# Cross-attention shift rows written by VectorE instead of by a transfer, alternating key and query rows, and a new order of the stages, in a decoder layer on eight cores

## The chip, the cores and the metric

The kernel runs on all 8 NeuronCores of one Trainium2 chip. The batch of 32 sequences is split evenly, 4 to a core (called batches below), and the cores don't talk to each other. The metric is the device time of one launch in microseconds, taken from the slowest core; lower is better. Engine names: PE is TensorE, DVE is VectorE, ACT is ScalarE, POOL is GpSimd, and SP is SyncE, which here only issues transfers.

## The reference, cut to what matters

One decoder layer, in fp32, with three residual blocks. `x` is 32 x 100 x 256 and the context is 32 x 361 x 256.

```
x = x + self_attention(layernorm(x))             # 16 heads of 16, RoPE, causal
x = x + cross_attention(layernorm(x), context)   # 16 heads of 16, 361 keys, biases
xn, sn = rmsnorm(x), rmsnorm(slot_embeds)        # then a soft mixture: 8 experts x 128 slots
logits = einsum("bnd,esd->bnes", xn, sn)
dispatch, combine = softmax(logits, tokens), softmax(logits, all slots)
slots = einsum("bnd,bnes->besd", xn, dispatch)
eo = gelu(slots @ w1 + b1) @ w2 + b2             # 256 -> 1024 -> 256 per expert
x = x + einsum("bmd,bnm->bnd", eo, combine)

# cross_attention, per head:
scores = (q @ k.T) / 4;  weights = softmax(scores);  out = weights @ v
```

## The kernel before

Every fp32 product is made of three passes over operands that are split in a rounded part (`_hi`) and the rest (`_lo`): hi by hi, hi by lo and lo by hi. A function `attention_and_routing` does both attentions and the routing logits, in the first 190 us; `experts` does the mixture in the other 219 us. The two are divided by a wait of the engines on each other, and the change touches the first alone.

Inside `attention_and_routing` each engine runs its own list of stages. The lists come from `stages`: time is cut in steps numbered -2 to 11, each stage has a lag in steps and a place between 0 and 1, and in every step the stages stand sorted by their place. The places come from four strings (`sa` self-attention, `cx` keys and values of the context, `xa` cross-attention, `rt` routing), plus small numbers written out by hand. Nothing else sets the order; semaphores hold each stage until its inputs are there, and each engine works its list strictly in turn. Step b (0 to 3) holds self-attention's queries, keys and scores of batch b; the keys and values of the context of batch b (`project_k`, `project_v`) stand in the same step. Cross-attention of batch b has its first scores in step 4 + b and its second pass in step 5 + b. So steps 5, 6 and 7 hold two cross passes each, and step 8 holds the last second pass alone.

Cross-attention goes over the scores twice. First pass: `c_scores` forms q.k for each head, and `c_find_max` (DVE) takes each row's maximum. `c_transpose_max` (PE) turns the maxima to rows, and `c_make_shift` (DVE) spreads them to 16 rows. Second pass: `c_scores_t` forms k.q with 112 contraction rows. 96 of them are the three passes of two heads (32 rows of hi, lo, hi each); the last 16 subtract the maximum in the same matmul: on the key side they hold a fixed 0/1 pattern ("pairs", filled once by POOL and copied by `place_pairs`), and on the query side the shift rows. Keys and queries come to these stacks by transfers from SP, 20 a batch: `place_k` (12 of 32 rows) and `c_place_q` (8 of 32 rows); the query's low part is placed by POOL. The shift rows are a 21st, `place_shift`: DVE writes 16 x 200 to `c_shift` and SP copies them eight times over into rows 96 to 111. `c_scores_t` of key block 0 waits for all of these.

`round_k` (ACT, L1251) writes the rounded keys to one buffer, and waits with the keys of batch b until `c_k_placed` has reached `PLACED[b - 1]`, that is until the transfers that read the buffer for batch b - 1, and those that bring the pairs in step 0, have landed. `spare_products` (PE, L554) are four products whose result nobody reads; they stand ahead of `c_scores` of head 0 and of `c_scores_t` of unit 0, for every batch but the first. At the end of steps 4 to 7 `round_slots` (ACT) and `leave_slots` (DVE, L1108) split one quarter of the slot table, whose transposed form lies in the PSUM tile `p_x` that `c_transpose_max` writes as well. Other names: `project_qk`, `rotate`, `sum_q` and `sum_k` form the rotated queries and keys of self-attention (tiles `q_rot`, `k_rot`); `leave_context` splits the context; `s_normalise` and `c_normalise` write `s_xn`; `bias_q` (DVE, L1043) adds the bias to the cross query, which `c_transpose_q` transposes; `s_find_max` writes `s_nmax`.

## Time and profile before

| | us |
|---|---|
| median of 3 timed runs | 411.26 |
| lowest and highest of the 3 | 410.63, 426.94 |
| profiled execution, its own time | 411.06 |
| its span, slowest core (core 4) | 409.3 |
| the other cores' spans | 405.8 to 409.2 |
| PE busy in the span | 370.7 (91%) |
| DVE, ACT, POOL busy | 263.4 (64%), 219.7 (54%), 126.7 (31%) |
| mean granted PE clock by core | 0.961 to 0.974 |

The page gives one profiled execution on its slowest core. An engine's share of busy time is an average over two very different halves, so it says little by itself. The view by stretches cuts the span at the starts of the steps, which are read off PE's timeline. In the timeline each line has the start, the duration, engine, line of the code, operation and tiles, and in square brackets the time that the engine stood idle just before, with what ended that idle time. In the view by stretches the clock column is the share of full speed that TensorE was granted: 1.00 is 2.4 GHz, and a stretch at the lower of its two levels, 1.2 GHz, reads near 0.5.

### The profile page before, as it was taken

The numbers are of one execution on the slowest core, as the hardware profiler recorded it, in microseconds if no ns is written. First come the engines' busy times: TensorE is split into PE (matmuls) and PEld (weight loads), VectorE is DVE, ScalarE is ACT, GpSimd is POOL, SyncE is SP. The second block draws the span as 40 slices with busy tenths as digits, with TensorE's granted clock in tenths as the row PEclk, the third lists the DMA queues.
The fourth block names the chain that finished last, engine by engine and source line by source line (L and its number), as shares of the span: only waits on it lengthen the run. The fifth ranks groups of instructions, "written<-read, shape, count | busy, mean of one in ns | idle before, by whom it ended". The sixth has DMA issues, their size and how long they took to land.

```text
span 409.3 us, 7335 instructions; the slowest of 8 cores (405.8 to 409.3 us)
## 1 busy us (share of the span) xinstructions
PE 370.7 (91%) x2728; PEld 318.4 (78%) x2728; DVE 263.4 (64%) x513; ACT 219.7 (54%) x410; POOL 126.7 (31%) x160
## 2 busy tenths in 40 slices
...
GB/s 183 191 166 130 110 114 182 78 123 61 102 99 31 51 2 12 82 23 117 102 83 46 91 105 115 1 117 102 102 36 83 109 110 2 117 105 2 0 2 40
DMA packets 17980, 34.04 MB, mean 83 GB/s; under 512 B 8144, under 2 KB 12472, under 8 KB 15768
## 3 DMA queue, kind: packets, MB, share of 16 engines
...
q0 software_dynamic: 512, 0.82, 0.9%
q8 instruction: 22, 0.36, 0.4%
...
HBM read 23.63 MB, written 0.41 MB: 59 GB/s over the span
## 4 chain that ended last, share of the span: by engine, by line
PE 52%; DVE 1%; issue 1%
PE ex_p_e L1641 22%; PE ex_p_h L1626 22%; PE ex_p_c L1657 3%; PE ex_p_l L1589 2%; PE ex_p_x L1607 2%; PE ex_p_l L1607 2%; PE ex_p_l L1597 1%; DVE ex_slots_lo L1716 0%; DVE ex_y L1752 0%; PE ex_p_c L1651 0%; DVE x_all L1759 0%; DVE ex_eo L1748 0%; DVE ex_inv L1757 0%; DVE ex_eo L1762 0%; DVE w_store L1739 0%
## 5 line engine op out<-in xcount | busy, mean ns | idle before, releaser
L1626 PE MATMUL ex_p_h<-ex_slots_hi,w_store 128*128 128x512 f32 x256 | 79.7, 392 | 0.0
L1641 PE MATMUL ex_p_e<-ex_w_hi,ex_h_hi 128*128 128x256 f32 x256 | 72.5, 283 | 0.0
L1641 PE MATMUL ex_p_e<-ex_w_hi,ex_h_lo 128*128 128x256 f32 x256 | 71.9, 281 | 0.0
L1641 PE MATMUL ex_p_e<-ex_w_lo,ex_h_hi 128*128 128x256 f32 x256 | 71.9, 281 | 0.0
L1724 DVE TENSOR_TENSOR ex_h_lo<-ex_h,ex_h_hi 128x512 fp32r<-128x512 f32 x64 | 43.3, 697 | 21.6 <-ACT ex_h_hi L1833 21.6
L1832 ACT ACTIVATE ex_h<-ex_p_h,b 128x512 f32<-128x512 f32 x64 | 44.2, 690 | 19.7 <-PE ex_p_h L1626 14.3
L1626 PEld LDWEIGHTS ex_p_h<-ex_slots_hi,w_store 128*128 128x128 f32 x256 | 47.5, 188 | 9.2
L1626 PE MATMUL ex_p_h<-ex_slots_lo,w_store 128*128 128x512 f32 x128 | 49.9, 390 | 0.0
L1641 PEld LDWEIGHTS ex_p_e<-ex_w_hi,ex_h_hi 128*128 128x128 f32 x256 | 48.3, 189 | 0.3
L1641 PEld LDWEIGHTS ex_p_e<-ex_w_hi,ex_h_lo 128*128 128x128 f32 x256 | 48.3, 189 | 0.3
L1641 PEld LDWEIGHTS ex_p_e<-ex_w_lo,ex_h_hi 128*128 128x128 f32 x256 | 48.3, 189 | 0.0
L1833 ACT ACTIVATE ex_h_hi<-ex_p_h,b 128x512 fp32r<-128x512 f32 x64 | 43.6, 682 | 0.0
L1863 POOL CAST ex_combine_hi<-ex_combine 128x400 fp32r<-128x400 f32 x8 | 4.1, 518 | 113.4 <-ACT ex_combine L1817 113.4
L1060 DVE TENSOR_REDUCE k_rot<-p_s 100x1 f32<-100x361 f32 x64 | 32.2, 526 | 10.8 <-PE p_s L765 6.7
L1872 POOL CAST ex_eo_hi<-ex_eo 128x258 fp32r<-128x258 f32 x30 | 27.7, 923 | 26.6 <-DVE ex_eo L1748 26.6
L1748 DVE TENSOR_TENSOR ex_eo<-ex_p_e,b 128x256 f32<-128x256 f32 x32 | 13.6, 425 | 30.5 <-PE ex_p_e L1641 30.5
L1286 ACT ACTIVATE eT<-p_e 120x400 f32<-120x400 f32 (+1 forms) x48 | 22.5, 504 | 18.1 <-PE p_e L781 17.7
L1626 PEld LDWEIGHTS ex_p_h<-ex_slots_lo,w_store 128*128 128x128 f32 x128 | 24.0, 188 | 5.5
L1874 POOL TENSOR_TENSOR ex_eo_lo<-ex_eo,ex_eo_hi 128x258 fp32r<-128x258 f32 x30 | 24.1, 805 | 2.4
L1739 DVE TENSOR_TENSOR w_store<-w_raw,w_store 128x2048 fp32r<-128x2048 f32 x8 | 21.7, 2709 | 0.0
L1823 ACT ACTIVATE ex_slots_hi<-ex_p_x,gamma_col 128x512 fp32r<-128x512 f32 x8 | 5.5, 687 | 26.8 <-PE ex_p_x L1607 26.8
L1832 ACT ACT_TABLE_LOAD x8 | 10.3, 1283 | 17.8 <-PE ex_p_e L1641 17.8
...
## 6 DMA issues: line engine op xcount, KB each, us to landing
...
```

The source lines that it names most:

```text
L1060: dve.tensor_reduce(c_nmax[:, h:h + 1], p_s[h % 2][0:S, 0:SC], X, ALU.max, negate=True).then_inc(c_max_ready, 1)
L1286: act.activation(eT[0:nk, u % ER].rearrange("k h q -> k (h q)"), p_e[u % 2][0:nk, 0:HP * S], ACT.Exp).then_inc(c_e_ready, 1)
L1607: mm = pe.matmul(to[:, b * P:(b + 1) * P], xn_tokens[:, b, c * P:(c + 1) * P], dispatchT[:, b, :], start=True, stop=True)
L1626: mm = pe.matmul(p_h[m % 3][:, 0:R], w[:, c, cols], a[:, c, :], start=n == 0, stop=n == 3 * DC - 1)
L1641: mm = pe.matmul(p_e[b % 2][:, 0:D], a[:, m, rows], w[:, m, :], start=m == 0 and n == 0, stop=m == HC - 1 and n == 2)
L1724: dve.tensor_tensor(h_lo[:, m, :], h[:, (HC * e + m) % 3, :], h_hi[:, m, :].bitcast(F32), ALU.subtract).then_inc(h_split, 1)
L1739: dve.tensor_tensor(first["w1_lo"][:], w1_raw[:].rearrange("p a b -> p (a b)"), first["w1_hi"][:].bitcast(F32), ALU.subtract).then_inc(w1_ ...
L1748: dve.tensor_tensor(eo[:, b, 0:D], p_e[b % 2][:, 0:D], b2[:, e % 2, :], ALU.add).then_inc(e_ready, 1)
L1832: act.activation(h[:, (HC * e + m) % 3, :], p_h[m % 3][:, 0:R], ACT.Gelu, bias=b1[:, e, m:m + 1]).then_inc(h_ready, 1)
L1833: act.activation(h_hi[:, m, :], p_h[m % 3][:, 0:R], ACT.Gelu, bias=b1[:, e, m:m + 1]).then_inc(h_ready, 1)
L1872: pool.tensor_copy(eo_hi[:, b, :], eo[:, b, :]).then_inc(eo_split, 1)
L1874: pool.tensor_tensor(eo_lo[:, b, :], eo[:, b, :], eo_hi[:, b, :].bitcast(F32), ALU.subtract).then_inc(eo_split, 1)
```

## The change

Five things, all in `attention_and_routing`:

- **Shift rows.** `place_shift` is gone. `c_make_shift` now has two halves; each reads the transposed maxima from PSUM and writes 16 rows x 800 elements straight into the query stack (four head pairs). `c_scores_t` waits for the first half at unit 0 and for the second at unit 6. The maxima lie in columns 96 to 111 of `c_nmax`, so that their transposed form is on the partitions that are written.
- **Alternating rows.** Hi and lo rows of keys lie in one tile `c_k`, and a stack holds hi and lo alternately, so that one transfer fills 64 rows. `c_place_q` issues 4 transfers for 8, `place_k` 8 for 12.
- **Semaphores.** The pairs count on `pairs_placed` and no longer on `c_k_placed`; `PLACED` becomes 8 a batch. The masks count on `x_in[2]`. The last pairs are copied from the stack of batch 1.
- **Spare products** stay, four as before, with another operand of the same size (`xw_hi["q"]`).
- **Order.** All strings but `cx`, and most of the numbers, are new, on all engines.

```diff
-        PLACED = [16 * n for n in (16, 28, 40, 54)]
+        PLACED = [16 * n for n in (8, 16, 24, 32)]
...
-        sa = places("v q max k back st0 o xn st1 mx0 qk st2 pv0 out mx1 pv2 pv1 st3 mx2 pv3 mx3")
+        sa = places("v q max k back st0 st1 xn o pv0 mx0 pv1 st2 out mx1 st3 pv2 qk mx2 mx3 pv3")
...
-                for kind in range(2):
-                    for m in range(P // KH):
-                        sp.dma_start(qp(b)[KH * kind:KH * kind + KH, 2 * m:2 * m + 2, :].bitcast(F32),
-                                     c_q_hi[KH * m:KH * m + KH].rearrange("p g i s -> p g (i s)").bitcast(F32)).then_inc(c_q_hi_placed[b % 2], 16)
-
-            def place_shift(b):
-                sp.wait_ge(c_shift_ready, b + 1)
-                sp.dma_start(qp(b)[3 * KH:SK].bitcast(F32), c_shift.bitcast(F32).unsqueeze(1).broadcast_to([H, PAIRS, 2 * S])).then_inc(c_q_hi_placed[b % 2], 16)
+                for m in range(P // KH):
+                    sp.dma_start(qp(b)[0:2 * KH, 2 * m:2 * m + 2, :].bitcast(F32),
+                                 c_q_hi[KH * m:KH * m + KH].rearrange("p g i s -> p (g i s)").bitcast(F32).unsqueeze(1).broadcast_to([KH, 2, KG * 2 * S])).then_inc(c_q_hi_placed[b % 2], 16)
...
-                    sp.dma_start(kp(b, j, HALF)[3 * KH:SK].bitcast(F32), kp(0, j, HALF)[3 * KH:SK].bitcast(F32)).then_inc(c_k_placed, 16)
+                    sp.dma_start(kp(b, j, HALF)[3 * KH:SK].bitcast(F32), kp(1 if b == B - 1 else 0, j, HALF)[3 * KH:SK].bitcast(F32)).then_inc(pairs_placed, 16)
...
-                for kind, t in enumerate((c_k_hi, c_k_lo, c_k_hi)):
-                    for m in range(P // KH):
-                        sp.dma_start(kp(b, 2 * m, 2)[KH * kind:KH * kind + KH].bitcast(F32),
-                                     t[KH * m:KH * m + KH].bitcast(F32)).then_inc(c_k_placed, 16)
+                for m in range(P // KH):
+                    sp.dma_start(kp(b, 2 * m, 2)[0:2 * KH].bitcast(F32),
+                                 c_k[KH * m:KH * m + KH].bitcast(F32)).then_inc(c_k_placed, 16)
+                for m in range(P // KH):
+                    sp.dma_start(kp(b, 2 * m, 2)[2 * KH:3 * KH].bitcast(F32),
+                                 c_k_hi[KH * m:KH * m + KH].bitcast(F32)).then_inc(c_k_placed, 16)
...
-                if u == 0:
-                    pe.wait_ge(c_q_hi_placed[b % 2], on_hi(b, 9))
+                if u == 0 and b:
+                    pe.wait_ge(pairs_placed, (4 if b + 1 < B else 6) * 16)
+                if n == 0 and t % (NT // 2) == 0:
+                    pe.wait_ge(c_shift_ready, 2 * b + 1 + t // (NT // 2))
...
-            def c_make_shift(b):
-                dve.wait_ge(c_maxT_made, b + 1)
-                if b:
-                    dve.wait_ge(c_q_hi_placed[(b - 1) % 2], on_hi(b - 1, 9))
-                dve.tensor_tensor(c_shift.rearrange("h (i s) -> h i s", i=2), p_x[0:H, 0:S].unsqueeze(1).broadcast_to([H, 2, S]),
-                                  parity.unsqueeze(2).broadcast_to([H, 2, S]), ALU.mult).then_inc(c_shift_ready, 1)
+            def c_make_shift(b, half):
+                if half == 0:
+                    dve.wait_ge(c_maxT_made, b + 1)
+                    dve.wait_ge(filled, PAIRS_FILLED)
...
+                pairs = slice(HALF * half, HALF * half + HALF)
+                dve.tensor_tensor(qp(b)[3 * KH:SK, pairs, :].rearrange("h j (i s) -> h j i s", i=2),
+                                  p_x[3 * KH:SK, 0:S].unsqueeze(1).unsqueeze(1).broadcast_to([H, HALF, 2, S]),
+                                  parity.unsqueeze(1).unsqueeze(3).broadcast_to([H, HALF, 2, S]), ALU.mult).then_inc(c_shift_ready, 1)
...
-            cross_part = [(c_make_shift, 1, xa["max"]), (leave_slots, 1, xa["slots"]), (c_divide, 2, xa["back"]),
-                          (c_leave_oT, 2, xa["o"]), (c_add_to_x, 2, xa["out"]), (c_leave_xnT, -1, xa["xn"]),
-                          (bias_q, -1, xa["q"] - 0.013), (c_leave_q, -1, xa["qT"]), (c_moments, -2, xa["st9"] - 0.1)]
+            cross_part = [(of(c_make_shift, 0), 1, xa["max"]), (of(c_make_shift, 1), 1, xa["max"] + 0.2), (leave_slots, 1, xa["slots"] + 0.139), (c_divide, 2, xa["back"]),
+                          (c_leave_oT, 2, xa["o"] - 0.026), (c_add_to_x, 2, xa["out"]), (c_leave_xnT, -1, xa["xn"] + 0.052),
+                          (bias_q, -1, xa["q"]), (c_leave_q, -1, xa["qT"] + 0.074), (c_moments, -2, xa["st9"] - 0.1)]
...
-            stages([(0, [(sum_k, -1, sa["qk"]), (after_first(lambda b: s_normalise(pool, b)), -2, sa["mx2"] + 0.026), (only(0, fill_pairs), -1, sa["xn"]), (only(0, leave_context, 0), -1, sa["xn"]), (only(0, clear_c_v), -1, sa["mx3"])]),
-                    (CONTEXT, [(after_first(leave_context), -1, cx["v2"])]),
+            stages([(0, [(sum_k, -1, sa["qk"] - 0.052), (after_first(lambda b: s_normalise(pool, b)), -2, sa["mx2"] - 0.009), (only(0, fill_pairs), -1, sa["xn"] - 0.026), (only(0, leave_context, 0), -1, sa["xn"]), (only(0, clear_c_v), -1, sa["mx3"])]),
+                    (CONTEXT, [(after_first(leave_context), -1, cx["v2"] - 0.139)]),
```

The order shows at three places. In each pair of fences the first is the kernel before.

GpSimd at the end of step 2 (`sum_k` of batch 3, the `k_rot` row; `leave_context` of batch 3, the `w_store` row; then `c_normalise` of batch 0, from `root_term` to `s_xn`):

```order
L1407 TENSOR_TENSOR k_rot<-shared,t_sin 100x512
L1415 TENSOR_TENSOR w_store<-shared,w_store 128x362
L72 TENSOR_TENSOR root_term<-rstd 100x1
L74 TENSOR_TENSOR root_term<-root_term,var 100x1
L76 TENSOR_SCALAR root_term<-root_term 100x1
L78 TENSOR_TENSOR rstd<-rstd,root_term 100x1
L1444 TENSOR_SCALAR s_xn<-x_all,mv,rstd 100x256
```

```order
L1422 TENSOR_TENSOR w_store<-shared,w_store 128x362
L1414 TENSOR_TENSOR k_rot<-shared,t_sin 100x512
L72 TENSOR_TENSOR root_term<-rstd 100x1
L74 TENSOR_TENSOR root_term<-root_term,var 100x1
L76 TENSOR_SCALAR root_term<-root_term 100x1
L78 TENSOR_TENSOR rstd<-rstd,root_term 100x1
L1451 TENSOR_SCALAR s_xn<-x_all,mv,rstd 100x256
```

`sum_k` has moved behind `leave_context` and stands directly ahead of `c_normalise`; the same swap stands in steps 0 and 1, ahead of `s_normalise`.

VectorE in step 5, from the shift of batch 0 (`t_sin<-p_x` before, `qm_hi<-p_x` after) to the low part of the cross output; `k_rot` rows are `c_find_max`, `q_rot<-p_q,b_q` is `bias_q`:

```order
L1066 TENSOR_TENSOR t_sin<-p_x,kinds 16x200
L1060 TENSOR_REDUCE k_rot<-p_s2 100x1 x2
L1034 TENSOR_TENSOR c_xnT_lo<-p_q,c_xnT_hi 128x200
L1060 TENSOR_REDUCE k_rot<-p_s2 100x1 x2
L989 RECIPROCAL rsum<-p_t 100x16
L991 TENSOR_TENSOR o<-p_t,rsum 100x256
L1060 TENSOR_REDUCE k_rot<-p_s2 100x1
L1043 TENSOR_TENSOR q_rot<-p_q,b_q 100x256
L1060 TENSOR_REDUCE k_rot<-p_s2 100x1
L998 TENSOR_TENSOR oT_lo<-p_t,oT_hi 128x200
```

```order
L1071 TENSOR_TENSOR qm_hi<-p_x,kinds 16x800
L1060 TENSOR_REDUCE k_rot<-p_s2 100x1 x4
L1034 TENSOR_TENSOR c_xnT_lo<-p_q,c_xnT_hi 128x200
L989 RECIPROCAL rsum<-p_t 100x16
L991 TENSOR_TENSOR o<-p_t,rsum 100x256
L1060 TENSOR_REDUCE k_rot<-p_s2 100x1 x2
L1071 TENSOR_TENSOR qm_hi<-p_x,kinds 16x800
L1043 TENSOR_TENSOR q_rot<-p_q,b_q 100x256
L1060 TENSOR_REDUCE k_rot<-p_s2 100x1 x2
L998 TENSOR_TENSOR oT_lo<-p_t,oT_hi 128x200
```

The shift has become two instructions of four times the length, and the second stands directly ahead of `bias_q`, which has moved behind two more maxima.

VectorE at the end of step 7, where `var` and `root_term` belong to the next batch's routing norm, `k_rot` rows are the last maxima of batch 3, `snT_lo` is `leave_slots`, and `route_store` begins step 8:

```order
L1108 TENSOR_TENSOR snT_lo<-p_x,snT_hi 128x512
L1060 TENSOR_REDUCE k_rot<-p_s2 100x1
L72 TENSOR_TENSOR root_term<-norm_term 100x1
L74 TENSOR_TENSOR root_term<-root_term,var 100x1
L76 TENSOR_SCALAR root_term<-root_term 100x1
L78 TENSOR_TENSOR norm_term<-norm_term,root_term 100x1
L1124 TENSOR_SCALAR xn_tokens<-x_all,mv,norm_term 100x256
L1060 TENSOR_REDUCE k_rot<-p_s2 100x1 x2
L1130 TENSOR_TENSOR route_store<-p_q,route_store 128x2x100
L1066 TENSOR_TENSOR t_sin<-p_x,kinds 16x200
```

```order
L1060 TENSOR_REDUCE k_rot<-p_s2 100x1
L72 TENSOR_TENSOR root_term<-norm_term 100x1
L74 TENSOR_TENSOR root_term<-root_term,var 100x1
L76 TENSOR_SCALAR root_term<-root_term 100x1
L78 TENSOR_TENSOR norm_term<-norm_term,root_term 100x1
L1130 TENSOR_SCALAR xn_tokens<-x_all,mv,norm_term 100x256
L1060 TENSOR_REDUCE k_rot<-p_s2 100x1 x3
L1114 TENSOR_TENSOR snT_lo<-p_x,snT_hi 128x512
L1136 TENSOR_TENSOR route_store<-p_q,route_store 128x2x100
L1071 TENSOR_TENSOR qm_hi<-p_x,kinds 16x800
```

`leave_slots` has moved from ahead of the last maxima to behind them; on ScalarE `round_slots` has moved likewise, from between exponentials 8 and 9 to behind exponential 11, so that on TensorE `c_transpose_max` of the last batch now follows on both.

## Rows read from the trace of the kernel before

**Rows 1.** Span and mean granted TensorE clock by core; cores 3, 4.
```profile
core 3: 405.8 us, clock 0.973
core 4: 409.3 us, clock 0.966
```

**Rows 2.** Busy time by engine in stretches of core 4, one per step.
```profile
core 4: us, PE busy (x) PEld busy (x) DVE busy (x) ACT busy (x) POOL busy (x), PEclk, DMA share, GB/s
...
29.90:49.80 19.90, 16.21 (x124) 12.62 (x122) 10.12 (x22) 7.55 (x21) 5.92 (x7) 0.91 0.63 130
...
101.30:120.20 18.90, 16.21 (x168) 12.08 (x167) 12.45 (x30) 8.09 (x20) 4.81 (x12) 0.91 0.49 111
...
137.80:155.00 17.20, 15.48 (x170) 11.50 (x171) 12.09 (x36) 7.84 (x22) 0.00 (x0) 1.00 0.05 7
155.00:172.90 17.90, 16.76 (x150) 13.20 (x150) 6.27 (x21) 8.21 (x22) 0.00 (x0) 0.62 0.13 29
...
190.00:409.30 219.30, 214.63 (x1428) 197.46 (x1428) 146.38 (x215) 134.88 (x187) 65.62 (x77) 1.00 0.22 74
```

**Rows 3.** Core 4's timeline, TensorE and GpSimd, step 0.
```profile
14.71 0.51 PE L549 MATMUL p_q<-snT_hi,s_xnT_hi 128*100 128x256 f32 x1 [4.03 <-DVE snT_lo L912]
...
24.15 0.37 PE L621 MATMUL p_s<-mask,ident 100*100 100x400 bf16 x1 [0.46 <-DMA qm_hi<-s_q_hi]
...
18.19 1.23 POOL L437 TENSOR_SCALAR s_xn<-x_all,mv,rstd 100x256 f32<-100x256 f32 x1
```

**Rows 4.** Core 4, step 1: timeline, and one stretch of half clock.
```profile
31.86 1.24 PE L549 MATMUL p_e<-w_store 128*128 128x362 f32 x6 [0.74 <-issue]
...
38.36 0.36 PE L568 MATMUL p_x<-ident,s_xn 100*128 100x100 f32 x2 [2.27 <-DVE s_kT L957]
...
36.55 0.56 ACT L1251 ACTIVATE c_k_hi<-p_e,b_k 128x362 fp32r<-128x362 f32 x1 [4.63 <-DMA k_store<-w_store]
...
39.90:43.40 3.50, 3.50 (x14) 2.58 (x13) 0.14 (x1) 0.07 (x1) 0.00 (x0) 0.53 0.57 131
```

**Rows 5.** Core 4's timeline, step 3: GpSimd, then TensorE.
```profile
61.92 1.78 POOL L1407 TENSOR_TENSOR k_rot<-shared,t_sin 100x512 f32<-100x512 f32 x1 [8.07 <-DVE t_sin L937]
67.26 0.96 POOL L1415 TENSOR_TENSOR w_store<-shared,w_store 128x362 fp32r<-128x362 f32 x1 [3.56 <-ACT w_store L1243]
...
70.88 0.39 PE L723 MATMUL p_q<-ident,s_xn 100*128 100x100 f32 x2 [0.87 <-POOL s_xn L1444]
...
85.12 0.55 PE L765 MATMUL p_s<-route_store,qm_hi 96*100 96x362 f32 x2 [0.86 <-DVE s_nmax L964]
```

**Rows 6.** Core 4's timeline, VectorE and TensorE, steps 0, 5 and 6.
```profile
25.36 0.68 DVE L935 TENSOR_TENSOR shared<-p_q,kinds 100x512 f32<-100x512 f32 x1
...
103.42 0.34 DVE L1066 TENSOR_TENSOR t_sin<-p_x,kinds 16x200 fp32r<-16x200 f32 x1
...
109.31 0.42 DVE L1043 TENSOR_TENSOR q_rot<-p_q,b_q 100x256 f32<-100x256 f32 x1 [0.88 <-PE p_q L549]
...
107.23 0.46 PE L781 MATMUL p_e<-qm_hi,route_store 112*121 112x200 f32 x2 [1.68 <-DMA qm_hi<-t_sin]
...
124.46 1.09 PE L554 MATMUL p_e<-snT_hi 128*128 128x512 f32 x4
```

**Rows 7.** Core 4's timeline, TensorE, from step 7 to 8.
```profile
153.15 0.46 PE L781 MATMUL p_e<-qm_hi,k_store 112*120 112x200 f32 x2 [0.60 <-ACT eT L1286]
153.91 0.41 PE L765 MATMUL p_s<-qm_lo,qm_hi 96*100 96x362 f32 x1 [0.30 <-DVE k_rot L1060]
...
155.88 0.43 PE L747 MATMUL p_x<-ident,k_rot 100*128 100x100 f32 x1 [0.49 <-DVE k_rot L1060]
```

**Rows 8.** Step 8 on core 4's half clock, and on cores 3, 6.
```profile
155.90:169.60 13.70, 13.51 (x106) 11.15 (x106) 3.73 (x13) 5.12 (x14) 0.00 (x0) 0.51 0.06 9
...
155.30:169.40 14.10, 11.74 (x150) 8.41 (x150) 6.15 (x21) 8.12 (x22) 0.00 (x0) 1.00 0.15 33
...
155.30:172.10 16.80, 14.49 (x151) 10.67 (x151) 6.14 (x21) 8.18 (x22) 0.00 (x0) 0.80 0.13 27
```

More of the change, by code:

```diff
@@ L402, in attention_and_routing @@
         AT_T = AT_L + S
-        FILLING = (((B - 2, xa["o"] + 0.001), (B - 2, xa["o"] + 0.003)), ((B - 2, xa["out"] + 0.002), (B - 2, 1.0)),
-                   ((B - 2, xa["out"] + 0.003), (B - 1, rt["xn"] + 0.001)), ((B - 1, xa["back"] + 0.002), (B - 1, 1.0)))
+        FILLING = (((B - 2, xa["o"] + 0.001), (B - 2, xa["o"] + 0.042)), ((B - 2, xa["out"] + 0.002), (B - 2, 1.0)),
+                   ((B - 2, xa["out"] + 0.042), (B - 1, rt["xn"] + 0.001)), ((B - 1, xa["back"] + 0.002), (B - 1, 1.0)))
         def context_bank(b, n):
@@ L616, in s_scores @@
                 if t == 0 and b == 0:
-                    pe.wait_ge(masks_in, 16 * 4)
+                    pe.wait_ge(x_in[2], 5 * 16)
                 if t or b:
@@ L875, in token_logits @@
                 token_products(pe, (p_s2, p_e2)[b % 2], xnT_hi, snT_hi, b).then_inc(logits_made, 1)
[L877 removed]
+            self_part = [(s_project_v, 0, sa["v"] - 0.078), (s_transpose_q, 0, sa["q"]), (s_transpose_max, 1, sa["max"]),
                          (s_transpose_k, 0, sa["k"]), (s_transpose_back, 2, sa["back"]), (s_transpose_xn, -1, sa["xn"]),
[L879 to L880 removed]
+                         (s_transpose_o, 2, sa["o"]), (project_qk, -1, sa["qk"] - 0.104), (s_project_out, 2, sa["out"] - 0.052),
+                         (only(B - 3, bias_values), 2, sa["pv3"] - 0.025)]
             for t in range(NT):
@@ L915, in s_moments @@
             def s_moments(b):
-                dve.wait_ge(x_in[b], 2 * 16 if b == 1 else 16)
+                dve.wait_ge(x_in[b], (1, 2, 5, 1)[b] * 16)
                 moments(dve, x, stats, mv, var, b, s_normed)
```

81 lines of the change are left out of this document (42 added, 39 removed).

## The prediction

> **What bounds the kernel now.** I began with the cores [rows 1]: the slowest, core 4, takes 409.3 us, the fastest, core 3, 405.8, and the granted clock differs with them. So the clock that TensorE is granted is part of the time, not only the work. Next came the stretches of core 4, one per step [rows 2]. From 190 us on, PE is busy 214.63 of 219.30 us at full clock; the change doesn't touch that part, and I leave it as it is. In the first 190 us PE is busy 12 to 17 us of each 17 to 20, and no other engine comes near: DVE, the next, has 12.45 of 18.9 in step 5. So PE is not full there, and nothing else is; the time of a step is PE's work at its clock plus the waits in PE's list. I therefore read PE's timeline for what ended each wait, and the stretches for where the clock was low.
>
> Three kinds stand out. In step 1 there are 19.90 - 16.21 = 3.7 us of PE waits [rows 2], of which 2.27 and 0.74 stand in two rows [rows 4]. The cause of the 2.27 is one engine further: ACT's `round_k` waited 4.63 us for a transfer from `w_store` to `k_store`, a copy of the pairs, which SP issues last, though the rounded keys have nothing to do with it [rows 4]. In step 5 the first `c_scores_t` waits 1.68 us for the shift transfer [rows 6]. At the end of step 7 there are 0.60, 0.30 and 0.49 us of small waits [rows 7], and after them PE runs 13.7 us at half clock, 0.51 [rows 8]. Core 3 does the same step in 14.1 us at full clock, core 6 in 16.8 with a shorter part of it slow, core 4 in 17.9 [rows 2, 8].
>
> **The change part by part.** The sum is made against the profiled execution's own time, 411.06 us, which is 1.8 above its span and 0.2 below the median of 411.26.
>
> Step 0. VectorE now takes the low parts of the value weights ahead of the rotation, so the 4.03 us wait at 14.71 shrinks by some 2.5. But what follows doesn't come earlier: GpSimd's `s_xn` is ready at 18.19 + 1.23 = 19.42, and the first scores at 24.15 waited for the query's transfer [rows 3]. These become the limit, and I take a gain of 0.2, between 0 and 1.0.
>
> Step 1. The pairs count on a semaphore of their own and `place_k` issues 8 transfers for 12, so `round_k` finds the buffer free. The 3.7 us of waits go. What is late next is the query path: `project_qk` of the next batch now stands behind the context's `project_v`, and on VectorE `rotate` and `sum_q`, four instructions of which the first takes 0.68 [rows 6], stand between the second and the third maximum, so that PE's third `s_scores` waits behind them; the transfer of the queries is also nearer to its reader. I put the new waits at 1.6, an estimate: two of the four instructions at the row's 0.68, and some 0.2 for the transfer. The half-clock stretch that follows the 2.27 us wait, 3.5 us at 0.53 [rows 4], would take 1.9 at full clock; with the wait gone I expect it to go as well: 1.6. Net 3.7 - 1.6 + 1.6 = **3.7**; 2.1 if the half-clock stretch stays or comes elsewhere, 5.3 if there are no new waits. Step 2 has the same moves without the wait for the pairs; I take nothing for it.
>
> Step 3. Here a move costs. GpSimd did `sum_k` of batch 3 at 61.92, in 1.78 us, in time that it had free, and then waited 3.56 us for ACT's `w_store` before `leave_context` [rows 5]. Now `sum_k` stands behind `leave_context` and directly ahead of `c_normalise`, whose `s_xn` PE already waits 0.87 us for [rows 5]. All of the 1.78 would make that wait 2.65; I take 2.3, since ACT rounds the context somewhat earlier, and so a loss of 1.4. The 0.86 us at the first `c_scores` [rows 5] are won, because the last self maximum now stands ahead of the value bias. A wait of this length was followed in step 1 by a half-clock stretch that costs 1.6 [rows 4], and I count one here. Net 0.86 - 1.4 - 1.6 = **-2.1**, or -0.5 without that stretch.
>
> Steps 5 to 7. A half of the new shift is 16 x 800 from PSUM. The trace has the same kind of operation at 16 x 200, 0.34 us, and 100 x 512, 0.68 us [rows 6]: 0.34 for 312 columns more, so 0.31 for 288 further, and 0.99 for 800. The bounds are 0.68, the longer of the rows, and 4 x 0.34 = 1.36, if nothing is shared. I take 1.0, so 2.0 a batch where 0.34 was. In step 5 the wait of 1.68 goes, as the first half needs no transfer. The second half stands directly ahead of `bias_q`, which had 0.88 us of idle time before it [rows 6] and now has one more maximum and 1.0 us ahead of it, while `c_transpose_q` has moved forward on PE; I expect PE to wait 1.0 there, bounds 0 and 2.0. So step 5 wins 0.7. In step 6 the transfer was hidden: the spare products, 1.09 us, ran while it landed [rows 6]. The halves don't gain there; `bias_q` costs 1.0 again, while waits like the 0.60 and 0.30 of step 7's end [rows 7], which come from `round_slots` standing between exponentials, go: -0.1. Step 7 has no `bias_q`: 0.9 less 0.3 for maxima behind a half, 0.6. Together **1.2**, between -1.5 and 3.5. In step 8 the spare products hide the first half.
>
> The other 8 transfers that are saved per batch (four of queries, four of keys) lie on SP, off PE's path outside step 1; they cost and win nothing.
>
> One rule of the Trainium skill (Trainium Kernel Development and Optimization, Best Practices) speaks against the new shift: "Always tile to 128 partitions". The rows agree with its sense, as 16 x 200 costs half of 100 x 512 with a sixteenth of the elements: laid over 128 rows, a half's 12,800 elements would be 100 columns, and cost no more than the 0.34 of 200. By the rule the change would lose by its width, 0.65 us a half; whether anyone waits for that is the last rival below.
>
> Step 8. The waits of 0.60 and 0.30 ahead of the half-clock part go. The 0.49 stays, at about 0.6, because `c_transpose_max` now follows on `leave_slots`. Whether the clock then holds is the open point: at core 3's length 3.8 are won, at core 6's 1.1, at core 4's nothing [rows 2, 8]. All eight cores have to hold it, as the slowest counts, so I take a value between the two better ones, **2.5**.
>
> Sum: 0.2 + 3.7 - 2.1 + 1.2 + 2.5 = 5.5, and 411.06 - 5.5 = **405.6 us**.
>
> **The rivals.** *The clock holds everywhere.* No half-clock stretch after the wait of step 3 (-0.5 for -2.1), and step 8 as on core 3 (3.8): 0.2 + 3.7 - 0.5 + 1.2 + 3.8 = 8.4, so 402.7. For it: core 3 ran step 8 at full clock before, and the waits go from which the half-clock parts followed. Against: core 3 lost its clock elsewhere, its mean is 0.973 [rows 1], so these parts move more readily than they vanish.
>
> *The clock gives the gains back.* The half-clock stretch of step 1 moves (2.1), step 3 costs 2.1, step 8 stays: 0.2 + 2.1 - 2.1 + 1.2 = 1.4, so 409.7. For it: four new waits, of 1 to 2.3 us, in steps 1 to 6.
>
> *It doesn't do what it says.* The transfers were hidden anyway: from step 6 on the spare products cover the shift, and `round_k` may wait as long for the eight transfers of the keys as it did for the pairs. Then only step 5's 0.7 and some 1.0 elsewhere are won: 409.4. Against it: the row names the copy of the pairs, which SP issues behind all of the keys.
>
> *VectorE becomes the bound in steps 5 to 7, and the kernel slower.* PE can run only two scores ahead of the maxima (`p_s` has two buffers), and the halves push maxima back by 1.0 each. If VectorE has less than 1.0 us idle ahead of the maxima behind a half, PE pays for all six: 6.0, and 2.0 for `bias_q`, less the 1.68. With step 1 at 2.1, step 3 at -2.1 and step 8 unchanged it is 411.06 + 6.3 - 2.1 + 2.1 = 417.4. Against it: in step 5 VectorE is idle for 18.9 - 12.45 = 6.4 us [rows 2], so four fifths of a half's cost should find room.
>
> **How the numbers follow.** Forecast 405.6 with 0.40; the clock holds 0.30; the clock gives back 0.13; it doesn't do what it says 0.10; VectorE the bound 0.07. The first two and the two behind them are within the bounds of the terms; adding all best ends (1.0, 5.3, -0.5, 3.5, 3.8) gives 398.0, all worst (0, 2.1, -2.1, -1.5, 0) 412.6. I cut a little on both sides: 398.5 to 412. About 2%, 8.2 us, is what a measurement of this kernel can tell from no change: faster than 403.0 has most of the second case and some of the first, 0.35; slower than 419.5 is the end of the last case alone, 0.03; within them 0.62.
>
> **What would show it.** Step 1: ACT's `round_k` without a wait for `k_store`, and the step near 16 us for 19.9. Step 3: PE's wait for `s_xn` above 2 us. Steps 5 to 7: `make_shift` rows of 16 x 800 near 1.0 us, no wait for a shift transfer, and a wait for `bias_q` near 1.0 at `c_transpose_q`. Step 8: its length and clock on each core. The prediction is wrong if half-clock stretches come in steps that had none, if the second half holds up more than `bias_q`, or if PE's list in steps 0 to 2 waits longer for the queries than the 1.6 that I put on it.

## The result, and the profile after

The changed kernel is a little faster: 409.94 us for 412.13 of the kernel before in the same session, medians of all 20 executions of each. The ratio is 0.9944, with an interval of 0.9927 to 0.9962, over those executions in which neither die ran at a lower clock than the other. That is 2.3 us, where 5.5 were forecast. The profiled execution took 410.29 us, its slowest core 408.5, and here the first thing to read is the spread of the cores:

```profile
core 1: 401.3 us, clock 0.973
...
core 3: 406.9 us, clock 0.976
...
core 4: 408.5 us, clock 0.967
```

Before, the cores lay between 405.8 and 409.3 [rows 1]; now core 1 is at 401.3, and cores 3 and 4 have hardly moved. So much was won, and something that hits some cores takes it back. The stretches of core 4, one per step as far as they are shown (steps 0, 1, 3, 5, 6, 7, 8, the part behind, and last one piece of step 0), tell where:

```profile
core 4: us, PE busy (x) PEld busy (x) DVE busy (x) ACT busy (x) POOL busy (x), PEclk, DMA share, GB/s
...
13.70:35.30 21.60, 14.30 (x75) 12.95 (x74) 9.13 (x20) 6.05 (x15) 9.92 (x10) 0.84 0.83 154
...
35.30:52.10 16.80, 15.85 (x123) 12.94 (x122) 10.21 (x23) 7.41 (x18) 4.51 (x8) 0.90 0.52 115
...
69.20:88.00 18.80, 16.81 (x136) 14.25 (x134) 10.17 (x27) 10.91 (x36) 6.00 (x14) 0.91 0.24 57
...
104.70:122.10 17.40, 15.68 (x168) 12.39 (x167) 13.85 (x30) 8.18 (x20) 3.69 (x10) 0.90 0.41 102
...
122.10:142.10 20.00, 17.16 (x172) 12.92 (x171) 15.56 (x37) 8.06 (x20) 4.72 (x8) 0.91 0.12 32
...
142.10:159.90 17.80, 16.14 (x168) 12.15 (x166) 13.76 (x36) 7.44 (x21) 0.00 (x0) 0.90 0.01 1
...
159.90:172.20 12.30, 11.10 (x155) 8.49 (x151) 7.00 (x20) 7.71 (x22) 0.00 (x0) 1.00 0.10 19
...
189.20:408.50 219.30, 214.64 (x1428) 197.48 (x1428) 146.33 (x215) 134.87 (x187) 65.49 (x77) 1.00 0.23 74
...
25.10:29.70 4.60, 4.58 (x22) 4.49 (x23) 1.61 (x4) 0.37 (x1) 0.00 (x0) 0.50 1.01 219
```

Step 1 has fallen from 19.90 to 16.80, step 5 from 18.90 to 17.40, step 8 from 17.90 to 12.30, at full clock [rows 2]. Step 7 has risen to 17.80. Its row of 17.20 in [rows 2] begins at the spare products, 1.1 us ahead of the first cross score; counted from that score, as after the change, it was 16.1 us (138.9 to 155.0), and DVE is busy 13.76 us in it for 11.64. Step 0 takes 21.60, with a piece of 4.6 us at half clock. In the part behind 190 us PE's busy time is the same to 0.01 us.

The cores differ, so I set the steps side by side as means over the eight. A step here runs from the first transpose of the queries of its batch (steps 0 to 3), the first cross score (4 to 7) or the transposed routing norm (8), read off each core's timeline of PE in the one profiled execution of each kernel; the first column is the time until step 0.

```
                 start    0    1    2    3    4    5    6    7    8  mean span
before            16.1 14.3 19.6 17.4 17.2 17.0 19.0 17.9 16.3 16.7  408.0
changed           13.9 19.6 16.5 17.1 18.6 16.7 17.4 19.1 17.0 12.3  404.6
e1 qk early       14.1 16.6 18.5 17.0 17.8 16.5 17.3 19.1 16.9 12.3  402.5
e4 POOL swap      14.5 18.9 16.8 17.0 16.6 16.6 17.4 19.3 16.9 12.3  402.5
e5 half late      14.2 18.7 16.3 17.0 18.0 17.1 17.5 19.1 16.6 12.7  403.7
e6 e1+e4+e5       14.2 16.8 18.4 17.0 16.6 16.8 17.8 19.1 16.6 12.7  402.3
e3 no spares      14.4 19.6 16.5 17.0 18.0 15.8 17.2 19.8 18.5 11.8  404.8
e2 old order      16.1 14.6 16.4 17.3 17.3 16.7 17.5 19.5 18.8 14.3  405.0
e9 slots last     15.8 14.6 18.4 17.4 17.2 16.9 19.0 16.6 15.2 14.3  402.0
e10 pairs' sem.   16.0 14.5 16.9 17.4 17.2 17.1 19.7 17.8 16.3 15.5  404.8
e12 e9+e10        16.0 14.2 17.2 17.4 17.3 16.9 20.3 16.7 15.2 14.3  401.9
e13 + 12 for 20   16.2 14.6 16.3 17.3 17.3 16.9 17.5 16.3 15.2 14.1  398.1
e11 + DVE shift   15.8 14.5 16.3 17.4 17.2 17.0 16.8 17.5 16.8 16.0  401.7
e14 shift 0 only  16.2 14.3 16.4 17.4 17.2 16.7 16.6 16.3 15.1 13.9  396.7
```

Step 0 first. SP issues a load of the context and right behind it the queries; PE's first score waits for them (cores 4, 4, 4, 4 and 1):

```profile
16.97 0.78 SPq L492 DMA_DIRECT2D shared<-in_ctx_t_dram  x1
...
17.79 0.71 SPq L480 DMA_DIRECT2D qm_hi<-s_q_hi  x1
...
25.12 0.57 PE L619 MATMUL p_s<-mask,ident 100*100 100x400 bf16 x1 [4.93 <-DMA qm_hi<-s_q_hi]
...
34.01 0.37 PE L619 MATMUL p_s<-mask,ident 100*100 100x400 bf16 x1 [1.42 <-DVE s_nmax L964]
...
22.47 0.37 PE L619 MATMUL p_s<-mask,ident 100*100 100x400 bf16 x1 [1.50 <-DMA qm_hi<-s_q_hi]
```

PE has nothing to do for 4.93 us, since `project_qk`, which filled this gap before (then 0.46 us were left [rows 3]), now stands two scores later. From 25.1 to 29.7 the clock is 0.50, the row above. Then the fourth score waits 1.42 us for the third maximum, which stands behind `rotate` and `sum_q`; before, the longest such wait of step 0 was 1.04. On core 1 the queries landed earlier, the wait was 1.50, and it reached step 1 at 30.6, core 4 at 35.3. Cores 3, 4 and 7 waited longest, 5.20, 4.93 and 4.59, and they are the three slowest of the eight.

The rows of steps 1 and 3 on core 4:

```profile
38.50 0.56 ACT L1257 ACTIVATE c_k<-p_e,b_k 128x362 fp32r<-128x362 f32 x1 [2.16 <-PE p_e L547]
...
67.89 0.96 POOL L1422 TENSOR_TENSOR w_store<-shared,w_store 128x362 fp32r<-128x362 f32 x1 [11.50 <-ACT w_store L1249]
...
68.81 1.59 POOL L1414 TENSOR_TENSOR k_rot<-shared,t_sin 100x512 f32<-100x512 f32 x1
...
72.76 0.39 PE L721 MATMUL p_q<-ident,s_xn 100*128 100x100 f32 x2 [1.99 <-POOL s_xn L1451]
...
87.99 0.57 PE L763 MATMUL p_s<-route_store,qm_hi 96*100 96x362 f32 x2
```

ACT's rounding of the keys waits 2.16 us for PE's own product, no longer 4.63 for a transfer [rows 4]. GpSimd's `sum_k` starts when `leave_context` ends, and PE waits 1.99 for `s_xn`, for 0.87 [rows 5]; the first cross score follows without a wait, for 0.86. Steps 5 to 8:

```profile
123.33 1.00 DVE L1071 TENSOR_TENSOR qm_hi<-p_x,kinds 16x800 fp32r<-16x800 f32 x1
...
129.44 1.00 DVE L1071 TENSOR_TENSOR qm_hi<-p_x,kinds 16x800 fp32r<-16x800 f32 x1
...
107.41 0.85 PE L763 MATMUL p_s<-k_store,qm_hi 96*100 96x362 f32 x2 [1.01 <-DVE k_rot L1060]
...
131.22 0.39 PE L735 MATMUL p_q<-ident,q_rot 100*128 100x100 f32 x2 [0.64 <-DVE q_rot L1043]
...
140.12 0.41 PE L763 MATMUL p_s<-k_store,qm_hi 96*100 96x362 f32 x1 [0.80 <-DVE k_rot L1060]
...
143.90 0.41 PE L763 MATMUL p_s<-qm_lo,qm_hi 96*100 96x362 f32 x1 [1.01 <-DVE k_rot L1060]
...
160.58 0.28 PE L745 MATMUL p_x<-ident,k_rot 100*128 100x100 f32 x1 [0.34 <-DVE snT_lo L1114]
```

A half of the shift is 1.00 us. PE waits 1.01 for a maximum behind the first half in step 5, and again in step 7 (143.90); in step 6 it waits 0.64 for `bias_q` behind the second half, and 0.80 for one of the last maxima. Of the 0.60, 0.30 and 0.49 at step 7's end [rows 7], the last has become 0.34, for `leave_slots`, the second 0.27, and the first is gone.

### The profile page after: what moved, and what is told of

It is laid out like the page before. It is cut to its first block, busy times and chain, and to the rows that moved or that the text cites. A ratio compares the mean times of both kernels' runs of the same rounds, so it can differ in the third digit from the quotient of the medians.

```text
span 408.5 us, 7309 instructions; the slowest of 8 cores (401.3 to 408.5 us)
## 1 busy us (share of the span) xinstructions
PE 371.1 (91%) x2728; PEld 320.1 (78%) x2728; DVE 273.2 (67%) x517; ACT 219.9 (54%) x410; POOL 125.0 (31%) x160
## 4 chain that ended last, share of the span: by engine, by line
PE 52%; DVE 1%; issue 1%
PE ex_p_e L1648 22%; PE ex_p_h L1633 22%; PE ex_p_c L1664 3%; PE ex_p_l L1596 2%; PE ex_p_x L1614 2%; PE ex_p_l L1614 2%; PE ex_p_l L1604 1%; DVE ex_slots_lo L1723 0%; DVE ex_y L1759 0%; PE ex_p_c L1658 0%; DVE x_all L1766 0%; DVE ex_eo L1755 0%; DVE ex_inv L1764 0%; DVE ex_eo L1769 0%; DVE w_store L1746 0%
## 5 line engine op out<-in xcount | busy, mean ns | idle before, releaser
L1755 DVE TENSOR_TENSOR ex_eo<-ex_p_e,b 128x256 f32<-128x256 f32 x32 | 13.6, 425 | 30.5 <-PE ex_p_e L1648 30.5
```

The source lines that it names most:

```text
L1755: dve.tensor_tensor(eo[:, b, 0:D], p_e[b % 2][:, 0:D], b2[:, e % 2, :], ALU.add).then_inc(e_ready, 1)
```

## Experiments

Ratios are against the kernel before, run in the same session.

**e1, `project_qk` of batch 1 early.**

```diff
-(project_qk, -1, sa["qk"] - 0.104)
+(only(1, project_qk, 1), -1, 0.37), (lambda b: project_qk(b) if b != 1 else None, -1, sa["qk"] - 0.104)
```

`rotate` and `sum_q` of batch 1 move likewise, to 0.40.

> The changed kernel, with project_qk, rotate and sum_q of batch 1 alone moved back ahead of the first self scores of step 0. In the changed kernel step 0 (from the first transpose of the queries of batch 0 to that of batch 1) takes 19.8 us on the mean of the cores, where it took 14.4 before; the start of it is 2.2 us earlier, so 3.2 us are lost. Theory of the order: TensorE has nothing to do while the query's transfer lands (1.3 to 5.2 us of waiting), loses its clock for it on six cores, and waits 1.42 us more for the third maximum, as rotate and sum_q stand ahead of it. Then step 0 shortens by 3 us or more on the mean, by 4 to 5 on core 4, and the kernel takes 405 to 407. Rival, the transfer: the queries land later because SP issues them right behind a load of the context, and nothing can be gained on that wait; then only the 1.42 and the 1.5 of the product itself move, the scores still start near 25, and step 0 shortens by less than 2.

Ratio 0.9879 (0.9848 to 0.991), 406.7 us. Step 0 fell by 3.0, as the theory of the order has it. But 2.0 came back in step 1; core 4:

```profile
24.07 0.37 PE L619 MATMUL p_s<-mask,ident 100*100 100x400 bf16 x1 [1.15 <-DMA qm_hi<-s_q_hi]
...
32.25 1.81 PE L547 MATMUL p_e<-w_store 128*128 128x362 f32 x6 [2.16 <-issue]
...
31.02 1.13 DVE L1015 TENSOR_TENSOR w_store<-shared,w_store 128x362 fp32r<-128x362 f32 x1
```

The queries are waited for 1.15 us, and the next `project_k` 2.16. Its context is split on ACT, GpSimd and VectorE once the values of batch 0 are done, and VectorE's share ends last, at 32.15: it stands behind the split of a weight and a self maximum. The waits of step 0 had covered this chain. The clock was the other gain: core 4 went from 0.967 to 0.988.

**e4, one swap on GpSimd.**

```diff
-(after_first(leave_context), -1, cx["v2"] - 0.139)
+(lambda b: leave_context(b) if 0 < b < B - 1 else None, -1, cx["v2"] - 0.139), (only(B - 1, leave_context, B - 1), -1, 0.82)
```

> The changed kernel with one swap on GpSimd: sum_k of batch 3 ahead of leave_context of batch 3 in step 2, as it was before. Theory: sum_k (1.78 us before) stands in the way of the first cross normalisation, TensorE's wait for s_xn in step 3 falls from 1.99 to 0.9 or less, step 3 from 18.6 to about 17.4 on the mean of the cores, and the kernel gains 1.0 to 1.5 us, more where a half-clock stretch goes with the wait. Rival: something else is late at the same place (the rounding of the context on ScalarE), the wait stays above 1.5 and nothing is gained.

Ratio 0.9896 (0.9872 to 0.992). Step 3 fell by 2.0, to 16.5 or 16.6 on every core:

```profile
65.02 1.78 POOL L1414 TENSOR_TENSOR k_rot<-shared,t_sin 100x512 f32<-100x512 f32 x1 [9.80 <-DVE t_sin L937]
...
66.77 0.96 POOL L1422 TENSOR_TENSOR w_store<-shared,w_store 128x362 fp32r<-128x362 f32 x1
...
70.41 0.39 PE L721 MATMUL p_q<-ident,s_xn 100*128 100x100 f32 x2 [0.95 <-POOL s_xn L1451]
```

`sum_k` runs while GpSimd has time, and PE's wait is 0.95 for 1.99. The other 1.0 goes with the clock, which was 0.91 in the changed kernel's step 3 on core 4, the row above.

**e5, the first half of the shift later; e6, three repairs at once.** The edit of e5:

```diff
-(of(c_make_shift, 0), 1, xa["max"])
+(of(c_make_shift, 0), 1, xa["mx3"] + 0.01)
```

> The changed kernel with the first half of the shift moved on VectorE from behind the first maximum of the step to behind the fourth, just ahead of its reader, the first transposed scores; TensorE's spare products (1.0 us) stand there. Theory: in the changed kernel the half holds up the maxima, TensorE waits 1.01 us for one of them in each of steps 5 to 7, and these 3 us are the reason why steps 6 and 7 became longer; behind the fourth maximum the spare products cover it, steps 5 to 7 shorten by 0.7 to 1.0 us each and the kernel by 2 to 3 us, 406 to 408 beside 411.6 of before. Rival: VectorE is the slower engine in the first third of these steps whatever its order, the wait comes back at the next maxima, and the three steps together win less than 1 us.

Ratio 0.9943 (0.9917 to 0.997): the rival. Steps 5 to 7 are together within 0.3 of the changed kernel. In core 4's step 6, VectorE, then PE, then the 7.4 us from the step's first maximum on, at 116.7, in one row (columns as above):

```profile
119.56 1.00 DVE L1071 TENSOR_TENSOR qm_hi<-p_x,kinds 16x800 fp32r<-16x800 f32 x1
...
122.43 1.00 DVE L1071 TENSOR_TENSOR qm_hi<-p_x,kinds 16x800 fp32r<-16x800 f32 x1
...
120.66 0.43 PE L781 MATMUL p_e<-qm_hi,k_store 112*121 112x200 f32 x2 [1.00 <-issue]
...
124.21 0.39 PE L735 MATMUL p_q<-ident,q_rot 100*128 100x100 f32 x2 [0.85 <-DVE q_rot L1043]
...
116.70:124.10 7.40, 5.13 (x46) 3.96 (x45) 7.05 (x14) 2.05 (x5) 1.41 (x2) 1.00 0.00 0
```

The wait for the maxima is gone, and 1.00 has come ahead of the first transposed score and 0.85 at `c_transpose_q`. VectorE is busy 7.05 of 7.40 us (6.54 in the 7.40 from the first cross score on): it is the bound there. Two places of the first half give the same time; other places weren't tried.

> The changed kernel with three places mended: project_qk, rotate and sum_q of batch 1 early (as in the run e1), sum_k of batch 3 ahead of leave_context (as in e4), and the first half of the shift behind the fourth maximum (as in e5). Theory: the three losses are independent, they add up: 2.6 of e1, 2.0 of e4 and 2 to 3 of e5 against the changed kernel, 402 to 404 beside 411.6 of before, ratio 0.977 to 0.982. Rival: what is won is in part waits that move on, or clock that is lost elsewhere; then the ratio is 0.984 or above.

Ratio 0.9868 (0.9826 to 0.991), 407.17 us: no better than e1 alone, the rival again. By the table, e4's gain in step 3 is kept, but step 1 stays at 18.4, e1's new wait, and steps 6 and 7 at 19.1 and 16.6.

**e3, no spare products.** Both blocks with `spare_products(..., 4)` in `c_scores` and `c_scores_t` are taken out.

> The changed kernel without the spare products at the first scores and at the first transposed scores of batches 1 to 3 (6 times 4 products, whose result nobody reads; the ones of the routing tail stay). Theory: those ahead of the transposed scores hid the shift transfer, which is gone, so they are pure length: 1.0 us each in steps 6, 7 and 8, 1.9 where the clock is low; 3 us or a little more are won, 406 to 407. Rival: TensorE waits there for the maxima anyway (0.5 to 1.0 us behind a half of the shift), so the products fill idle time; without them the wait takes their place and the clock falls oftener: within 1 us of the changed kernel, or slower.

Ratio 0.9934 (0.9908 to 0.996), no different from the changed kernel: the rival. 24 products fewer, and steps 6 and 7 are 0.6 and 1.5 us longer; the granted clock lies at 0.942 to 0.962, where it was 0.967 to 0.979. Step 4, at whose end four of the products stood, is 0.9 shorter, step 5 0.2 and step 8 0.5.

**e2, the whole new mechanism in the old order.** All tables of places as before, `c_make_shift` at `xa["max"]` and `xa["max"] + 0.2`.

> The old order on all engines, with everything else of the change: shift rows written by VectorE in two halves (the second at the place that the new order gives it), alternating rows and 12 transfers, separate semaphore for the pairs. Theory: the gain of step 1 (3.1 us on the mean of the cores) comes from the pairs' own semaphore, that of step 5 (1.6) from the shift; both are here without the loss of step 0, so the kernel takes 406 to 408. Step 8 keeps its old length, 14.1 where the clock holds. Rival, the order pays: the mechanisms alone win the 1.7 of step 5 and give it back behind the halves (1.0 for each half that maxima wait behind), the step 1 wait turns into another, and the kernel takes 409.5 to 412, and step 8 stays at 16 to 18 on most cores.

Ratio 0.9927 (0.9902 to 0.9953), 409.33 us, nearer to the rival. Step 1 has its whole gain and step 5 too, but steps 6 and 7 are 1.6 and 2.5 longer than before. In step 8 it is the other way round than the rival has it: seven cores run it at full clock in 13.8 us, though the three waits ahead of it are all there. Core 0, PE and then step 8 in one row:

```profile
153.39 0.46 PE L781 MATMUL p_e<-qm_hi,k_store 112*120 112x200 f32 x2 [0.60 <-ACT eT L1292]
154.15 0.41 PE L763 MATMUL p_s<-qm_lo,qm_hi 96*100 96x362 f32 x1 [0.30 <-DVE k_rot L1060]
...
156.12 0.31 PE L745 MATMUL p_x<-ident,k_rot 100*128 100x100 f32 x1 [0.49 <-DVE k_rot L1060]
...
155.20:169.00 13.80, 11.49 (x153) 8.53 (x150) 7.86 (x22) 8.12 (x22) 0.00 (x0) 1.00 0.11 26
```

So the new order as a whole brought nothing measurable: it won in steps 7 and 8 and at the start, and lost in steps 0 and 3.

**e9, the slots' split at the end of the step, alone, in the kernel before.**

```diff
-(leave_slots, 1, xa["slots"])
+(leave_slots, 1, xa["mx15"] + 0.035)
-(round_slots, 1, xa["slots"])
+(round_slots, 1, xa["st11"] + 0.03)
```

The spare products read `xw_hi["q"]`, as in the change.

> The kernel before, with round_slots moved behind exponential 11 and leave_slots behind the last maximum, as the new order has them (the spare products read another operand of the same size, so that the slot tables may be written then). Theory of the prediction: the waits of 0.60 and 0.30 at the ends of steps 6 and 7 go, and with them the half-clock stretch of step 8: step 8 falls from 16.7 to 14.5 or less on the mean of the cores, and the kernel gains 2 to 3 us. Rival: the stretch hangs on something else, be it the shift transfer, the rest of the order or the moment at which it is looked at; step 8 stays above 16, and the kernel is within 1 us of 411.6, as leave_slots now holds up the transpose of the maxima by 0.3 to 0.6 in each step.

Ratio 0.9904 (0.9872 to 0.9937), the theory and more. Two stages moved, and they win as much as the whole change, or more. Steps 6, 7 and 8 on core 3, then PE at the transposed maxima:

```profile
118.80:135.00 16.20, 15.27 (x170) 11.16 (x169) 12.58 (x36) 7.84 (x20) 4.88 (x8) 1.00 0.21 47
...
135.00:150.20 15.20, 14.37 (x150) 10.74 (x153) 11.54 (x34) 7.22 (x21) 0.00 (x0) 1.00 0.05 8
...
150.20:164.00 13.80, 11.69 (x158) 8.50 (x162) 6.39 (x22) 7.99 (x23) 0.00 (x0) 1.00 0.11 18
...
151.94 0.28 PE L747 MATMUL p_x<-ident,k_rot 100*128 100x100 f32 x1 [0.65 <-DVE snT_lo L1108]
```

16.20, 15.20 and 13.80 us, all at full clock; on the mean of the cores 1.3, 1.1 and 2.4 less than before. The 0.65 for `leave_slots` is there, as expected, and matters little. Steps 6 and 7 are shorter at full clock already, 16.2 and 15.2 for 17.6 and 16.1. The 2.4 of step 8 are nearly all clock: six cores held it, where two had. That the moved stages are the reason is not shown, as in e2 the clock held without the move, and in e11, below, it was lost in spite of it.

**e10, the pairs' own semaphore, alone.** In the kernel before, `PLACED` is (12, 24, 36, 48) x 16, `place_pairs` counts on `pairs_placed`, and `c_scores_t` waits for it.

> The kernel before, with the pairs on a semaphore of their own (the masks share one with the input of batch 2, as in the change); 20 transfers, the shift transfer and the old order stay. Theory: ACT's rounding of the keys waited for the pairs alone; its wait of 4.63 us goes, step 1 falls from 19.6 to 16.5 to 17 us on the mean of the cores, and the kernel gains 2.5 to 3 us, nearly all that the old order with the whole new mechanism gains (0.9927). Rival: the twelve transfers of the keys land hardly earlier than the pairs, so the fewer transfers are what pays: step 1 stays above 18 and the kernel gains less than 1.5 us.

Ratio 0.9947 (0.9926 to 0.9967): the theory, with 2.2 us won, a little less than its 2.5 to 3. Step 1 is 16.9 for 19.6, and ACT waits 1.22 us for PE's product and for no transfer:

```profile
32.60 0.56 ACT L1253 ACTIVATE c_k_hi<-p_e,b_k 128x362 fp32r<-128x362 f32 x1 [1.22 <-PE p_e L549]
```

**e12, e13, e11, e14: a staircase in the old order.** e12 is e9 with e10. e13 adds the alternating rows, so 4 transfers of queries and 8 of keys for 20, with the shift still by transfer. e11 has, on top of that, all shifts by VectorE (it is e2 with the slots last). e14 is e13 with the shift of batch 0 alone by VectorE.

> The kernel before with two small parts of the change only: the slots' split at the end of the step (e9) and the pairs on their own semaphore (e10). 20 transfers a batch, the shift by transfer, the old order otherwise. Theory: both gains are there, 0.9904 and 0.9947, step 1 near 16.9, steps 6, 7, 8 near 16.6, 15.2 and 14.3: ratio 0.984 to 0.987, faster than the whole change (0.9944). Rival: the clock gives a part back, as in the sums of the change: 0.989 or above.

Ratio 0.9896 (0.9867 to 0.9925): the rival. In step 5 the shift's wait stayed, and on cores 0 and 3 it was followed by half clock until the step took 23.7 on both. On other cores PE waits for queries; core 1 in step 1, core 5 at the end of step 5:

```profile
39.35 0.37 PE L621 MATMUL p_s<-mask,ident 100*100 100x400 bf16 x1 [1.00 <-DMA qm_hi<-s_q_hi]
...
118.29 0.41 PE L765 MATMUL p_s<-k_store,qm_hi 96*100 96x362 f32 x1 [1.63 <-DMA qm_hi<-c_q_hi]
```

The self queries are late in step 1 on six cores, by 0.53 to 1.00 us, and the cross queries of batch 2 on five, by 0.31 to 2.73.

> As e12, with alternating rows, so 12 transfers of keys and queries for 20 (the shift rows still come by their transfer). Theory: the transfers lie off the path once the pairs have their own semaphore, so this is e12 within 0.003. Rival: fewer transfers free SP and the queues, the queries of step 0 and the cross queries land earlier, and another 1 us or more is won.

Ratio 0.9841 (0.9803 to 0.9879): the rival, to my surprise. Fewer transfers won 0.9 us in step 1, and 2.8 in step 5. Neither of the waits for queries that e12 has is left on any core. On the mean of the cores that is 0.6 of the 0.9 in step 1 and 0.8 of the 2.8 in step 5. The other 2.0 go with the clock of step 5, 0.64 on cores 0 and 3 in e12, 0.75 on core 2, the worst, in e13. The shift's wait is hardly shorter, 1.43 us on core 0, but on five of eight cores the clock held through step 5:

```profile
115.30:122.70 7.40, 6.93 (x64) 4.99 (x66) 5.71 (x15) 3.20 (x9) 1.04 (x2) 1.00 0.10 14
...
102.27 0.46 PE L786 MATMUL p_e<-qm_hi,route_store 112*121 112x200 f32 x2 [1.43 <-DMA qm_hi<-t_sin]
```

The first row is a stretch of 7.4 us near the start of step 6: VectorE is busy 5.71 there and PE 6.93, where e5 had 7.05 and 5.13. Counted from the first cross score in both, it is 5.55 and 6.93 for 6.54 and 5.75.

> The old order with the whole new mechanism (as e2) and the slots' split at the end of the step (as e9). Theory: VectorE is the bound in the first third of steps 6 and 7, where the shift transfer had been hidden, so the halves cost there what they cost in e2 (step 6 19.5 and step 7 18.8 on the mean of the cores, beside 18.0 and 16.3 of before): steps 6 and 7 stay above 17.5 and 17 where e9 had 16.6 and 15.2, step 5 keeps its 17.5, and the kernel is 2 to 3 us slower than e13. Rival: the loss in e2 came from the slots' split between the maxima, on top of the halves; with the split at the end it goes, steps 6 and 7 are near 17 and 15.5, and this kernel is as fast as e13 or faster.

Ratio 0.9894 (0.9869 to 0.9919): the theory in the time, 2.3 us slower than e13. Against e13, steps 6 and 7 are 1.2 and 1.6 longer and step 5 0.7 shorter. Against e2 they are 2.0 and 2.1 shorter, so the rival has a part in it. Step 8 lost clock on five cores, 0.70 or 0.71 in it and 17.3 to 17.4 us, though the slots' split is moved; on three it took 13.6.

> As e13, with the shift of batch 0 alone written by VectorE in two halves; those of batches 1 to 3 by transfer. Theory: only step 5 has no spare products to hide the transfer, so all of the shift's gain, 1.5 us, is there (19.0 to 17.5 on the mean of the cores), and none of its loss in steps 6 and 7: ratio 0.0035 below that of e13, near 0.981. Rival: the halves hold up the maxima of step 5 as they do in steps 6 and 7, and less than 0.7 us is won.

Ratio 0.9755 (0.9723 to 0.9788), 400.6 us: more than the theory has, but not by its mechanism. Step 5 is 16.6 on all eight cores, and they end within 396.0 to 397.5; two of them, and a wait of core 0's step 5:

```profile
core 0: 396.6 us, clock 0.991
...
core 4: 396.3 us, clock 0.996
...
101.14 0.85 PE L768 MATMUL p_s<-k_store,qm_hi 96*100 96x362 f32 x2 [1.01 <-DVE k_rot L1067]
```

On the five cores that held their clock, step 5 took 16.5 to 16.6 in e13 too. On core 0 the 1.43 us for the transfer have become 1.01 for a maximum behind the first half and 0.53 for one behind the second. What e14 wins in step 5 is on the three cores where e13's clock fell (18.1, 20.9 and 18.1 us).

This version beats the kernel before by 10 us and the change by 7.8 (0.9944 - 0.9755 = 0.0189, times 411).

## Why the prediction was wrong

The sign was right and the time lies in the range, but the size, 5.5, is more than twice the 2.3 measured, and that it isn't further off is luck: step 8 won 3.1 more than its term, while steps 0 and 5 to 7 lost 8.6 against theirs. Step by step, on core 4, for which the sum was made (profile to profile):

**Step 0 is the step that failed.** "I take a gain of 0.2, between 0 and 1.0"; measured a loss of 4.7: the transposes of batch 1 came at 35.3 for 30.6. I had the limit right, the queries' landing, and the move of `project_qk` too, but I charged that move to step 1 alone, at 1.6. In step 0 it empties PE just while the queries land. On core 4 the first score comes 1.0 later (25.12 for 24.15); then follow the product's own 1.5, a wait for a maximum that is 0.4 longer (1.42 for 1.04, and it holds up the fourth score, not the third), and nearly 2 us of half clock. e1 puts the product back, and step 0 gains 3.0 on the mean and 5.7 on core 4. Two of the signs that I named came with it: a wait for the queries far above 1.6 us, 4.93 on core 4, and half clock in steps that had none, there 0, 6 and 7.

**Steps 5 to 7 failed too.** 1.2 forecast; on core 4 it was 18.9 to 17.4, 17.7 to 20.0 and 16.1 to 17.7, a loss of 2.5. The price of a half was right, 1.00 measured for 0.99. What failed is "four fifths of a half's cost should find room", drawn from VectorE's idle time over the whole step: in the 7.4 us in which both halves stand there is next to none (e5). e11 against e13 prices the shift by VectorE at 1.2 and 1.6 in steps 6 and 7. So the last rival's mechanism was at work, in two steps, at about half its price. The rest is clock: in the changed kernel the cores that held it took 18.6 to 18.7 and 16.4 us in steps 6 and 7, for 17.6 and 16.1 before, and core 4, which lost some in both (0.91 and 0.90), 1.3 more in each. The wait at `bias_q` was 0.64 in step 6, none in step 5, for 1.0.

**Step 8 was undersized.** 2.5 forecast, 5.6 measured: some 3.8 by the clock, which held on all eight cores, against my doubt, and 1.8 that the sum didn't have, as the new order's step 8 is shorter by itself, 12.3 us for 14.1 [rows 8] at full clock. The reason that I gave for the clock, the waits at step 7's end, is not borne out. In e9, without two of them, six cores held it; but in e2, with all three, seven did, and in e11, again without two, only three. What decides it stays open.

**Step 1** gave 3.1 of 3.7; e10 shows the cause that I named. **Step 3** lost 1.5 for 2.1, by the swap that I named (e4). **The transfers**, to which I gave nothing ("they cost and win nothing"), are worth 0.9896 - 0.9841, about 0.5% in e13, though the two intervals overlap a little. They are on PE's path: with 20 it waited for queries in steps 1 and 5 on most cores (e12), with 12 on none (e13). The large terms hid this miss.

The sum of core 4's terms is -4.7 + 3.1 - 1.5 - 2.5 + 5.6, with 0.8 in other steps: 0.8, the difference of its spans. On the mean of the cores it is 3.3. The 2.3 measured lie between: the slowest core is one of the three that waited longest for their queries.

On the rule that I weighed, to tile to 128 partitions: the rows give a time that follows the columns, 1.00 us for 16 x 800 and 0.34 for 16 x 200, both on 16 partitions. The Trainium skill (VectorE: DVE Perf Modes, Why `tensor_reduce` can't reduce along partition axis) says that each of the 128 lanes works by itself and streams along the free dimension, and these rows agree. What the 1.00 cost the kernel hung on where the instruction stood: no more than the transfer's wait in step 5 (e14 against e13 where the clock held), 1.2 us in step 6 (e11 against e13).

What stays open: why the clock held in step 5 on five cores in e13 and on all eight in e14, and in step 8. Each kernel has one profile, and the same kernel's cores differ.
